# Graph network kernel: the rest visits of the message stage move from its end to its head

## What was changed

The loop of rest visits now runs ahead of step 0's work on every engine. It has six semaphores of its own, the last `fed` buffer (2), the last slot of `z` (3) and the second halves of the one-hot and PSUM buffers. GpSimd issues step 0's gathers, then the visit's, then those of steps 1 and 2, and waits for `rest_over` only at step 3. SyncE and ScalarE feed steps 0 and 1 ahead of the loop. TensorE and ScalarE wait for `rest_over` before step 0; VectorE raises it after its loop. Semaphores of other stages (`dve_step`) are merged into one shared `late_step`, which makes room for the new ones. The core of the diff:

```diff
@@ pass_messages, sync @@
-            for s in range(STEPS):
-                if s >= FED:
-                    sp.wait_ge(z_done, s - FED + 1)
-                feed(s % FED, s, [])
+            for s in range(FED - 1):
+                feed(s, s, [], fed_in[s])
             with sp.Fori(0, rest_steps(sp, k)) as n:
...
-                    sp.wait_ge(seg_added, x + (STEPS + 1))
-                    feed(0, s, [v * Q_WIDE] * Q_SPANS)
+                    sp.wait_ge(rest_pe, x * R_PE + 1)
+                    feed(R_FED, s, [v * Q_WIDE] * Q_SPANS, rest_fed)
+            sp.wait_ge(rest_over, 1)
+            for s in range(FED - 1, STEPS):
+                if s >= FED:
+                    sp.wait_ge(z_done, s - FED + 1)
+                feed(s % FED, s, [], fed_in[s % FED])
@@ gpsimd @@
+            gathers(0)
+            with pool.Fori(0, rest_visits(pool, k)) as x:
+                pool.wait_ge(rest_dve, x * R_DVE + R_ROWS)
+                nc.gpsimd.tensor_tensor(rest_turn[:, :], rest_rows[:, :], rest_rows[:, :], ALU.add)
+                for j in range(STEP_TILES):
+                    gather(R_SLOT, j, rest_rows[:, j:j + 1], rest_rows_in)
+            for s in range(1, STEPS):
+                if s == SLOTS - 1:
+                    pool.wait_ge(rest_over, 1)
                 if s >= SLOTS:
                     pool.wait_ge(squared, s - SLOTS + 1)
                     pool.wait_ge(seg_done, s - SLOTS + 1)
-                for j in range(STEP_TILES):
-                    t = s * STEP_TILES + j
-                    gather(s % SLOTS, j, k.rows[:, t:t + 1])
-
-            with pool.Fori(0, rest_visits(pool, k)) as x:
-                pool.wait_ge(rest_made, x + 1)
...
+                gathers(s)
@@ vector: the same operations, ahead of turned_hot(0, ...) @@
             nc.vector.memset(k.seg[:, :, :], 0.0).then_inc(seg_added, 1)
+            dve.wait_ge(sq_added, 1)
+            dve.wait_ge(seg_added, 1)
+            with dve.Fori(0, rest_steps(dve, k)) as n:
+                s, span, more, before = rest_entry(dve, k, n)
+                with dve.Fori(before, before + more + 1) as x:
...
+                    dve.wait_ge(rest_pe, x * R_PE + (R_SUMS + 1))
+                    nc.vector.tensor_tensor(mine, mine, ps_s[:, R_TWO, 0:D], ALU.add).then_inc(rest_dve, 1)
+                    dve.wait_ge(rest_dve, done + R_SUMMED)
+            dve.sem_inc(rest_over, 1)
             turned_hot(0, 0, 0, 1, step_nodes(0))
@@ scalar @@
-            for s in range(FED):
+            for s in range(FED - 1):
                 feed_rows(s)
+            with act.Fori(0, rest_visits(act, k)) as x:
...
+            act.wait_ge(rest_over, 1)
+            feed_rows(FED - 1)
             edge_mlp(0, 0)
@@ tensor @@
+            pe.wait_ge(w_set, 1)
+            pe.sem_inc(rest_pe, 1)
+            with pe.Fori(0, rest_visits(pe, k)) as x:
+                pe.wait_ge(rest_fed, (x + 1) * FEED)
...
+            pe.wait_ge(rest_over, 1)
             edges(0, 0, 1)
-            pe.wait_ge(w_set, 1)
             messages(0, 0, 0)
...
-            with pe.Fori(0, rest_visits(pe, k)) as x:
-                edges(x + STEPS, 0, x + (FED_USES + 1))
-                messages(x + STEPS, 0, 0)
-                sums(x + STEPS, 0, 0)
```

More of the change, by code:

```diff
@@ L77, with __init__ @@
 class Chain:
-    def __init__(self, eng, sem):
-        self.eng, self.sem, self.n = eng, sem, 0
+    def __init__(self, eng, sem, n=0):
+        self.eng, self.sem, self.n = eng, sem, n
     def __call__(self, ins):
@@ L141, in program @@
         gen_conv(nc, k)
+        k.late_step, k.late_steps = ctx.enter_context(nc.semaphore("late_step")), 0
         k.p_rows = nc.dram_tensor("p_rows", (NP + 1, D), F32, kind="Internal").ap()
@@ L1110, in prepare_messages @@
         w_in, row_set, rows_in, const_in = sem("w_in"), sem("row_set"), sem("rows_in"), sem("const_in")
-        asked, given, dve_step, act_step = sem("asked"), sem("given"), sem("dve_step"), sem("act_step")
+        asked, given = sem("asked"), sem("given")
         shift_ready, shift_done, const_ready = sem("shift_ready"), sem("shift_done"), sem("const_ready")
@@ L1150, in _ @@
         def _(dve):
-            step = Chain(dve, dve_step)
+            step = Chain(dve, k.late_step, k.late_steps)
             nc.vector.memset(w[D:D + 1, 0:2 * D], 0.0).then_inc(row_set, 1)
@@ L1189, in _ @@
             step(nc.vector.tensor_tensor(k.x[:, :, :], k.x[:, :, :], node[:, :, :], ALU.add))
+            k.late_steps = step.n
         @block.scalar
@@ L1306, in pass_messages @@
         ps_s = ctx.enter_context(nc.psum_tensor("ps_e_seg", [P, 2, BANK], F32))
-        pool_made, w_set, rest_step, rest_made = sem("pool_made"), sem("w_set"), sem("rest_step"), sem("rest_made")
+        pool_made, w_set = sem("pool_made"), sem("w_set")
+        rest_fed, rest_rows_in, rest_dve, rest_act, rest_pe, rest_over = (
+            sem(n) for n in ("rest_fed", "rest_rows_in", "rest_dve", "rest_act", "rest_pe", "rest_over"))
+        R_FED, R_SLOT, R_TWO = FED - 1, SLOTS - 1, 1
+        R_ROWS, R_HOTS, R_ADDED, R_SUMMED, R_DVE = 2, 4, 5, 7, 7
+        R_EDGE, R_RELU, R_SQUARE, R_ACT = 1, 2, 3, 3
+        R_EDGES, R_MESSAGES, R_SUMS, R_PE = 1, 2, 3, 3
         fed_in = [sem(f"fed_in{n}") for n in range(FED)]
@@ L1322, in _, with feed @@
         def _(sp):
-            def feed(fed, s, lows):
-                sp.dma_start(attr[0:PRODUCTS, fed, :], k.attr_parts[:, bass.ds(s * STEP, STEP)]).then_inc(fed_in[fed], 16)
+            def feed(fed, s, lows, landed):
+                sp.dma_start(attr[0:PRODUCTS, fed, :], k.attr_parts[:, bass.ds(s * STEP, STEP)]).then_inc(landed, 16)
                 sp.dma_start(dst_rows[D:P, fed, :], k.dst_row[bass.ds(s, 1), :, :].rearrange("a c e -> (a c) e").unsqueeze(1)
-                             .broadcast_to([COPIES, Q_WIDE // COPIES, STEP])).then_inc(fed_in[fed], 16)
+                             .broadcast_to([COPIES, Q_WIDE // COPIES, STEP])).then_inc(landed, 16)
                 for n, low in enumerate(lows):
-                    sp.dma_start(w_q[D:P, fed, n, :], k.q_rows[bass.ds(low, Q_WIDE), :]).then_inc(fed_in[fed], 16)
+                    sp.dma_start(w_q[D:P, fed, n, :], k.q_rows[bass.ds(low, Q_WIDE), :]).then_inc(landed, 16)
             sp.wait_ge(pool_made, 1)
-            for s in range(STEPS):
-                if s >= FED:
-                    sp.wait_ge(z_done, s - FED + 1)
-                feed(s % FED, s, [])
+            for s in range(FED - 1):
+                feed(s, s, [], fed_in[s])
             with sp.Fori(0, rest_steps(sp, k)) as n:
@@ L1340, in _, with gather, gathers @@
                     v = nc.s_assert_within(sp.snap(x - before + span), 0, N_SPANS - 1)
-                    sp.wait_ge(seg_added, x + (STEPS + 1))
-                    feed(0, s, [v * Q_WIDE] * Q_SPANS)
+                    sp.wait_ge(rest_pe, x * R_PE + 1)
[5 more added lines that the diff above has]
+                feed(s % FED, s, [], fed_in[s % FED])
         @block.gpsimd
         def _(pool):
-            def gather(slot, j, rows):
+            def gather(slot, j, rows, landed):
                 nc.gpsimd.indirect_dma_start(z[:, slot, j, :], None, k.p_rows, bass.IndirectOffsetOnAxis(rows, 0)) \
-                    .then_inc(rows_in[slot], 16)
+                    .then_inc(landed, 16)
             nc.gpsimd.memset(attr[:, :, :], 1.0).then_inc(pool_made, 1)
-            for s in range(STEPS):
+            def gathers(s):
+                for j in range(STEP_TILES):
+                    t = s * STEP_TILES + j
+                    gather(s % SLOTS, j, k.rows[:, t:t + 1], rows_in[s % SLOTS])
+            gathers(0)
+            with pool.Fori(0, rest_visits(pool, k)) as x:
+                pool.wait_ge(rest_dve, x * R_DVE + R_ROWS)
+                nc.gpsimd.tensor_tensor(rest_turn[:, :], rest_rows[:, :], rest_rows[:, :], ALU.add)
+                for j in range(STEP_TILES):
+                    gather(R_SLOT, j, rest_rows[:, j:j + 1], rest_rows_in)
+            for s in range(1, STEPS):
+                if s == SLOTS - 1:
+                    pool.wait_ge(rest_over, 1)
                 if s >= SLOTS:
@@ L1356, in _ @@
                     pool.wait_ge(seg_done, s - SLOTS + 1)
-                for j in range(STEP_TILES):
-                    t = s * STEP_TILES + j
-                    gather(s % SLOTS, j, k.rows[:, t:t + 1])
-            with pool.Fori(0, rest_visits(pool, k)) as x:
-                pool.wait_ge(rest_made, x + 1)
-                nc.gpsimd.tensor_tensor(rest_turn[:, :], rest_rows[:, :], rest_rows[:, :], ALU.add).then_inc(pool_made, 1)
-                for j in range(STEP_TILES):
-                    gather(0, j, rest_rows[:, j:j + 1])
+                gathers(s)
         @block.vector
@@ L1370, in turned_hot @@
                 dve.wait_ge(fed_in[fed], FEED * uses)
-                if not isinstance(s, int) or s >= 2:
+                if s >= 2:
                     dve.wait_ge(z_done, s - 1)
@@ L1419, in _ @@
```

(80 more changed lines are left out.)

## The program it belongs to

```python
def _mlp(h, W, b, gamma, beta):
    h = jax.nn.relu(h @ W + b)
    mu = jnp.mean(h, axis=0)
    var = jnp.mean(jnp.square(h - mu), axis=0)
    return gamma * (h - mu) * jax.lax.rsqrt(var + EPS) + beta
node_feat = _mlp(x, W_node, b_node, g_node, beta_node)
edge_feat = _mlp(edge_attr, W_edge, b_edge, g_edge, beta_edge)
message = jnp.concatenate([x[row], x[col], edge_feat], axis=1)
message = _mlp(message, W_msg, b_msg, g_msg, beta_msg)
agg = jax.ops.segment_sum(message, col, num_segments=N)
return agg + node_feat
```

## Baseline

| | before |
| --- | --- |
| median of 3 runs (lowest, highest) | 2875.82 us (2868.82, 2880.22) |
| profiled execution, its time | 2889.03 us |
| its span in the trace | 2887.3 us |
| TensorE busy, matmul | 2017.2 us (70%) |
| VectorE busy | 1397.1 us (48%) |
| GpSimd busy | 1001.0 us (35%) |
| ScalarE busy | 783.4 us (27%) |
| gathers of the message stage (L1348) | 784, mean 1067 ns, 836.9 us busy |
| idle time of GpSimd before them | 345.4 us, of it 246.9 us "issue" |

### One profiled run, no edit

How to read it: one execution, slowest core, us unless ns; L and a number is a source line. 1 busy time by engine, 2 the same in 40 slices (tenths; PEclk the granted TensorE clock), 3 DMA queues, 4 the chain that set the end, 5 groups by cost and what they waited for, 6 DMA issues and landing times. The chain is left out here.

```text
span 2887.3 us, 50896 instructions
## 1 busy us (share of the span) xinstructions
PE 2017.2 (70%) x15441; PEld 1628.4 (56%) x15442; DVE 1397.1 (48%) x2559; ACT 783.4 (27%) x1318; POOL 1001.0 (35%) x1142
## 2 busy tenths in 40 slices
PE   1787777778999999678555665665655666665489
PEld 0333344458999999645345554554645555554477
DVE  7856766655444444555533343343433333333642
ACT  1686456641111111121221221222222222221110
POOL 3211211121000000000077676677776676773000
PEclk9979978878999999889756565556566555555789
DMA  4211111120000000700122222222222222222100
GB/s 136 88 48 39 40 62 58 55 73 1 2 2 2 2 2 18 286 1 4 35 53 47 49 52 47 48 51 48 50 48 48 49 49 49 49 50 27 58 3 16
DMA packets 86627, 132.89 MB, mean 46 GB/s; under 512 B 48616, under 2 KB 55656, under 8 KB 86462
## 3 DMA queue, kind: packets, MB, share of 16 engines
q1 hardware_dynamic: 40398, 83.53, 8.6%
q0 software_dynamic: 25344, 38.98, 6.7%
q10 hardware_dynamic: 20720, 8.06, 1.3%
HBM read 95.89 MB, written 34.58 MB: 45 GB/s over the span
## 5 line engine op out<-in xcount | busy, mean ns | idle before, releaser
L1348 POOL DMA_INDIRECT counts<-p_rows,rows x784 | 836.9, 1067 | 345.4 <-issue 246.9
L1526 PE MATMUL ps_e_z<-e_w_q,counts 128*128 128x96 f32 x1584 | 330.5, 395 | 350.2 <-issue 182.4
L929 PE MATMUL ps_hop<-y,counts 128*128 128x192 f16 x6250 | 525.9, 247 | 25.1 <-DVEq L816 14.1
L929 PEld LDWEIGHTS ps_hop<-y,counts 128*128 128x128 f16 x6250 | 520.4, 98 | 30.5 <-DVEq L816 14.2
L1526 PEld LDWEIGHTS ps_e_z<-e_w_q,counts 128*128 128x128 f32 x1584 | 314.7, 304 | 376.6 <-issue 204.1
L1537 PE MATMUL ps_e_seg<-counts 128*128 128x96 f32 x1584 | 323.7, 371 | 124.8 <-issue 108.2
L1537 PEld LDWEIGHTS ps_e_seg<-counts 128*128 128x128 f32 x1584 | 295.4, 278 | 185.2 <-issue 184.6
L585 PE MATMUL ps_counts<-hot_w,hot_p 128*128 x1196 | 296.2, 381 | 128.4 <-DVE hot_p L559 73.5
L559 DVE TENSOR_TENSOR hot_w<-iota_w,places_now 128x1600 f16<-128x1600 f16 x300 | 297.1, 990 | 179.8 <-PE ps_counts L585 165.4
L1406 DVE SCALAR_TENSOR_TENSOR seg<-ps_e_seg,part_masks,seg 128x96 f32 x196 | 53.1, 312 | 501.4 <-remote 475.4
L1475 ACT ACTIVATE counts<-ps_e_u 96x1024 f32<-96x1024 f32 x99 | 100.9, 1019 | 693.3 <-remote 540.0
(11 more groups left out here) (343 smaller groups left out, 2193.2 us busy)
## 6 DMA issues: line engine op xcount, KB each, us to landing
counts<-count_rows SPq DMA_DIRECT2D x30, 800.0 KB, 6.6
count_rows<-attr_split SPq DMA_DIRECT2D x25, 800.0 KB, 3.8
counts<-p_rows,rows POOLq DMA_INDIRECT x784
e_attr<-attr_parts SPq DMA_DIRECT2D x99, 72.0 KB
attr_parts<-attr_split SPq DMA_DIRECT2D x9, 784.0 KB, 16.3
attr<-attr_parts SPq DMA_DIRECT2D x50, 140.6 KB
e_dst_rows<-dst_row SPq DMA_DIRECT2D x99, 64.0 KB
e_w_q<-q_rows ACTq DMA_DIRECT2D x392, 12.0 KB
```

Source lines behind the costliest of these rows:

```text
L929: mm = pe.matmul(ps[:, r, 0:2 * D], k.counts[:, m, b, :], y[:, odd, b, :], start=b == 0, stop=b == NB - 1)
L1348: nc.gpsimd.indirect_dma_start(z[:, slot, j, :], None, k.p_rows, bass.IndirectOffsetOnAxis(rows, 0)) \
L1526: mm = pe.matmul(ps_z[:, two, j // (STEP_TILES // 2), at:at + D], u_hot[:, two, j * P:(j + 1) * P], w_q[:, fed, j // Q_TILES, :], start=Tr ...
```

## Timing with the edit

About level: a run takes 0.3% less time than it did.

| | before | after |
| --- | --- | --- |
| median of 20 runs (lowest, highest) | 2880.34 us (2865.60, 2888.36) | 2868.32 us (2860.84, 2884.30) |
| ratio of the times | | 0.997, interval 0.9956 to 0.9984 |
| profiled execution: time, span | 2889.03, 2887.3 us | 2868.76, 2866.9 us |
| first and last gather of the steps | 1445.1 and 2626.2 us | 1445.1 and 2631.4 us |

The ratio means 8.6 us less (1 - 0.997 of 2880.34), between 4.6 and 12.7; the medians lie 12.0 us apart. The twenty runs of either kernel spread over more than 20 us, so the two profiled executions, 20.4 us apart in span, are read for what waits for what and not for the size of the gain.

What follows compares the result with a forecast made beforehand. The prediction took GpSimd, which issues the gathers, to bound the message stage. Its terms, -28 us at the end and +11, +1 and +2 us at the head, summed to -14 us: 2862 us, range 2849 to 2877.

Steps and rivals of the forecast that it cites:

- The visit's 28 us at the end lie wholly on the path: End of the stage: one rest visit in series costs about 28 us, all on the path that sets the end.
- Its gathers add 11 us to GpSimd's stream: Head of the stage: the visit's index operation and eight gathers add 10.9 us to GpSimd's stream.
- The 1 us for the loop's own work: Head, GpSimd: loop work of the visit adds about 1 us, an estimate from 0.93 us of issue.
- The steps are released near 1480, and step 0's buffer costs 2 us: Head: steps start near 1480; step 0's buffer comes free near 1501, GpSimd wants it near 1499.5; 2 us counted.
- The 23 us of the visit: Head: the visit was taken to last 23 us after 1456, which releases the steps near 1480.
- the prediction's interval: Head: from step 0's add, near 1491, to its buffer coming free, near 1501.
- GpSimd waits only 1.2 us for TensorE and the others run behind with slack: Whole message stage: GpSimd's gathers bind it, waits for TensorE total 1.2 us, other engines run behind with slack.
- The strongest way to the other side: Head: consumers' 25 to 33 us delay isn't caught up, GpSimd waits 14 us or more at steps 4 to 7; 2877 us.
- the sum of -14 us: Whole kernel: -28 at the end, +11 gathers, +1 loop work, +2 for step 0's buffer.
- the gain of over 0.5%: Whole kernel: faster by over 0.5%, chance 0.50, against 0.40 within 0.5% and 0.10 slower by over 0.5%.
- the wide range: Whole kernel: a time from 2849 to 2877 us, around the predicted 2862 us.

## Looking back

### Why the prediction was right about the end of the stage and wrong about its head

The main cause of the measured outcome: the rest visit, 28 us in series at the end of the stage, costs most of that again at the head. With the visit left out altogether the changed kernel took 24.0 us less, give or take 9 (2902.92 against 2926.89 us, both with the same bounds assertions added in an early stage, which make both kernels slower). The trace of the kernel after shows where the time goes: GpSimd issues the visit's gathers for 10.4 us, and waits 14.1 us more before the gathers of steps 3 and 4. Step 4's gathers begin 23.6 us later than before the change (1511.23 against 1487.61). Step 5's begin 20.1 us later (1523.30 against 1503.19), because the kernel before waits 5.91 us at that place and the kernel after doesn't:

```profile
1523.30 0.94 POOL L1360 DMA_INDIRECT counts<-p_rows,rows  x1 [0.30 <-issue]
```

Of the 28.1 us taken from the end, 8.0 are left against these 20.1, near the measured 8.6 (4.6 to 12.7). What becomes of the 20.1 us later in the stage is not shown. In the traces of before and after 5.2 us are left at the last gather (2631.4 against 2626.2), and GpSimd's waits for buffers over the whole stage are about the same, 98.4 and 99.5 us. In the two traces with the assertions the visit makes the time from the first to the last gather 24.6 us longer (1193.3 against 1168.7). The kernel before and the kernel without a visit are within 0.2 us of each other when step 5 begins, and 12.4 us apart at the last gather (1181.1 and 1168.7), so one pair of traces doesn't decide it.

**The visit's 28 us at the end lie wholly on the path: right, within the uncertainty.** After the change the first reduction starts 0.46 us after the last step's sum starts, where it took 28.6 before, and the kernel without a visit came out 31 us (give or take 10) under the kernel before, if the assertions' cost is taken out by their ratio.

**Its gathers add 11 us to GpSimd's stream: right,** 10.4 us. The 1 us for the loop's own work was too much: the first gather of the visit came 0.16 us after its index operation.

**The steps are released near 1480, and step 0's buffer costs 2 us: this step failed.** The 23 us of the visit were read from the end of the stage, where GpSimd has nothing else to do. There the visit's sums are added 0.2 us after their records end (2664.71), as the trace of the kernel before shows:

```profile
2661.01 3.70 PE L1537 MATMUL ps_e_seg<-counts 128*128 128x96 f32 x16 [12.21 <-ACT counts L1484]
...
2664.92 0.25 DVE L1455 TENSOR_TENSOR seg<-seg,ps_e_seg 128x96 f32 x1 [2.19 <-PE ps_e_seg L1537]
```

At the head GpSimd streams the gathers of steps 1 and 2 meanwhile, and the visit's sums were released at 1490.82 us, 11.3 us after their matmul records end. The Trainium skill, in Perfetto Trace Analysis under "Tensor Engine Instruction (MATMUL, LD_WEIGHTS)", says that the end of a matmul in the profile is estimated from its size: "the TE profile time is a model, not a measurement". The trace agrees: the records end at 1479.48, and VectorE, released by that sum, starts at 1490.82. So GpSimd waited 6.31 us for the visit and then 8.36 us for step 0's buffer: 14.1 us more than usual where 2 were counted. From there on the prediction's interval holds: step 0's rows were added at 1499.97, and its buffer was free 11.3 us later, at 1511.23, where it had counted about 10.

Three runs show that the streaming gathers are what held the sum. With GpSimd held before step 1, the sum was added 0.2 us after its records end; with GpSimd held before step 2, 0.2 us. With a buffer of its own for the visit, so that GpSimd streamed on through step 3, it came 21.1 us after, GpSimd's wait grew to 27.47 us, and the time rose by 14.5 us (2941.37 against 2926.89). The place of the wait moves, but most of it stays: held before step 1, GpSimd waited 12.79 us there and 4.56 us before step 4, and held before step 2 it waited 6.35 and 2.62 us. In both the time was the same within its uncertainty.

**GpSimd waits only 1.2 us for TensorE and the others run behind with slack: wrong, and this lies behind the failed step.** The 1.2 us are the waits that the trace can tie to a TensorE record. Beside them the gathers' line of the kernel before has idle time ended by "remote", in this view of it:

```profile
  remote: 96.9, 39
```

What such a wait is shows in the timeline of the kernel before, where VectorE's sum and GpSimd's next gather are released together:

```profile
1470.88 3.70 PE L1537 MATMUL ps_e_seg<-counts 128*128 128x96 f32 x16 [1.91 <-ACT counts L1484]
...
1502.58 0.54 DVE L1406 SCALAR_TENSOR_TENSOR seg<-ps_e_seg,part_masks,seg 128x96 f32 x2 [16.81 <-remote]
...
1503.19 1.88 POOL L1348 DMA_INDIRECT counts<-p_rows,rows  x1 [5.91 <-remote]
```

Both wait for step 1's sums on TensorE, whose records had ended 28.0 us before (1474.58), so no record stood next to their release, and GpSimd's waits for buffers are nearer to 98 us than to 1.2. Of the remote waits 24 are longer than half a microsecond, 92.4 us in all, each before the first gather of a step; most are near 4 us, and they recur over the whole stage. So the stage was not bound by GpSimd alone, the sums already came late in the kernel before, and 20.1 of the 23.6 us by which step 4's gathers start later were still there at step 5.

**The strongest way to the other side,** GpSimd waiting another 14 us or more at the buffers of steps 4 to 7 because the consumers' later start isn't caught up, had the waits better than the sum: they came to 14.1 us, but 6.3 of them at step 3, for the visit's end. It was given a time of no gain at all, 2877 us; the runs keep 8.6 us of gain.

**The base:** the sum of -14 us was set on 2875.82 us, the median of three runs. Twenty runs give 2880.34. The forecast gain of 14 compares with 8.6 (4.6 to 12.7) measured, and the gain of over 0.5%, to which it gave the largest chance, did not come about. The measured 2868.32 us lies in the wide range all the same. With 10.4 and 14.1 us in its sum in place of 11, 1 and 2, it would have come to 3.5 us of gain. That the runs kept more agrees with the waits that the kernel before had at the head too, of which its sum knows nothing.

### What to carry to other kernels

Price moved work by what runs beside it at its new place: from its index operation on GpSimd to its last sum the same rest visit took 22 us (2642.69 to 2664.92) where GpSimd had nothing else to do, and 35 us (1455.36 to 1490.82) under a stream of gathers. Before calling an engine the bound, add the waits that end in "remote" to those with a name, and find out what they wait for. An earlier gather is no gain when it delays the work that frees the buffers: streaming one step further cost 14.5 us here, give or take 9.

### What the runs showed of the hardware

What TensorE releases can come far later than its records end while GpSimd issues indirect gathers: 11.3 us after the change, 9.9 us in the same kernel with the assertions and 21.1 us with one more step of gathers, against 0.2 us with GpSimd at rest. The release came 4.8 to 6.0 us after the stream of gathers had stopped. It isn't so for every matmul: in the kernel after, at 1496.21 us, the messages of step 0 were run and added on time (their records end at 1499.94, the addition starts at 1499.97) while gathers were being issued. What holds the release, GpSimd's work, the traffic of its descriptors or TensorE itself, was not tried and stays open. It wasn't the arrival of code that released the sums: between 1477 and 1492 us the kernel after moved 256 DMA packets, all of them on the gathers' queue and none on a queue for instructions.

Bounds assertions on loads of loop limits, on three engines of one early stage, delayed the message stage by 52 to 64 us in five traces (its first gather at 1497.5 to 1509.2 us in place of 1445.1).
